# A two-layer hypergraph convolution on one core: z's first tile scaled ahead of v's last rounding, two squares on GpSimd, casts of H spread over z and q, another order of the sums and of q's pairs

## The chip, the core and the metric

The kernel runs on one NeuronCore of a Trainium2 chip. Its engines are TensorE (PE in the profile), VectorE (DVE), ScalarE (ACT), GpSimd (POOL) and SyncE (SP), which only issues transfers here. Each works through its own queue in program order, and they wait for each other by semaphores. The metric is the device time of one execution in microseconds (us); less is better.

## The reference

Eight graphs with 1024 nodes and 256 features each pass through two hypergraph convolutions and two normalisations.

```python
def hypergraph_conv(x, adj, W, b):
    H = (adj != 0).astype(x.dtype)
    w = adj.reshape(N, -1)[:, :C]
    xw = jnp.einsum('ncd,hd->nch', x, W)
    Dn = jnp.einsum('nce,ne->nc', H, w)
    Dn = jnp.where(Dn > 0, 1.0 / Dn, 0.0)
    Be = H.sum(axis=1)
    Be = jnp.where(Be > 0, 1.0 / Be, 0.0)
    m = Be[:, :, None] * jnp.einsum('nce,nch->neh', H, xw)
    out = Dn[:, :, None] * jnp.einsum('nce,neh->nch', H, m)
    return out + b
h = jax.nn.relu(hypergraph_conv(x, adj, W1, b1))
h = layer_norm(h, gamma, beta)
y = hypergraph_conv(h, adj, W2, b2)
x = _layernorm(x + (y + x), axis=-1)
```

adj is 8 x 1024 x 1024, W1 is 512 x 256, W2 is 256 x 512, all in float32.

## The kernel before

**Stages of one graph on TensorE.** Five products follow one another: u = H^T x (line 880), v = H (u/B) (line 887), z = W1 v with the bias (lines 943, 948, 959), q = W2 applied to relu(z) (line 992), p = H^T q (line 1001) and s = H (p/B) (line 1018). The two aggregations of u, v, p and s are 64 matmuls of 128x512 each. To keep float32's precision with the faster format, each value is split in a high part (rounded by ScalarE) and a rest (the difference, taken by GpSimd), and both are multiplied; u and p are read out by `scaled_lo` on ScalarE, `combine` into `whole` on VectorE, `mid[.., 0:D]` on ScalarE and `mid[.., D:2D]` on GpSimd (lines 323 to 333 and 459, 396 to 404 and 485).

**From v to z.** v has four groups g. VectorE reads each from its bank (`store_v`, line 625, into `v_bank`), ScalarE rounds it (`v_high`, line 344), GpSimd takes the rest (`v_low`, line 468), VectorE a mixed term (`mix_v`, line 631). z has T = 8 tiles t, four for each half h of the nodes. Each tile gets four matmuls (`z_main`), then ScalarE scales it in its bank and adds the bias (`scale_z`, line 359), then TensorE adds two matmuls (`z_mix`). z_mix(t) stands behind z_main(t + 2) in TensorE's queue (LAG = 2).

**From z to q.** VectorE takes the relu of each tile into `hidT` (`relu_z`, line 637). ScalarE squares it (`square_hidden`, line 373), and VectorE adds the four squares of a half in `sqsum` (`add_square`, lines 701 and 705). `square` has two buffers. When a half's sum is whole, ScalarE and GpSimd split it (`split_sum`, line 353, and line 473), TensorE sums it over the partitions (`sum_squares`, line 974), and VectorE picks the diagonals (`node_sums`, line 738) and adds epsilon (line 743). q's K = 8 tiles are taken in four pairs i. For each, VectorE forms the variance (lines 751 and 754), GpSimd raises it to the power -0.5 (`rstd`, line 477), VectorE scales q into `whole` (`store_q`, line 763), ScalarE rounds it and GpSimd takes the rest into `feat` (lines 388 and 481). p's matmuls wait for these parts, each k for its own.

**Work for the next graph, in VectorE's queue.** `set_h16` (line 509) turns one of eight tiles of adj into the zeros and ones of H in bfloat16; casts 0 to 3 stand before z's first relu, 4 and 5 among the relus, 6 and 7 in q's first two pairs. `row_sum` (line 527) forms D for a tile: 0 and 1 in q's last two pairs, 2 to 4 behind the last pair, 5 to 7 among p's combines. `residual` (line 693) prepares half of the output, once in each of q's first two pairs. `even_h` and `x_low` (lines 514 and 518) follow p.

**What sets the order.** It is written out by hand: each engine has its own function, and graph 0, a loop over graphs 1 to 6 and graph 7 run the same body. SyncE's queue loads adj as H's casts free its four slots, and the parts of x and the transposes of H behind `residual` and the last cast.

## Time and profile before

| what | us |
|---|---|
| median of 3 runs | 756.57 (754.37 to 756.96) |
| the profiled execution, its own time | 759.36 |
| its span, first to last instruction | 757.4 |
| TensorE busy | 711.9 (94%) |
| VectorE busy | 584.6 (77%) |
| ScalarE busy | 351.6 (46%) |
| GpSimd busy | 330.5 (44%) |
| mean granted clock of TensorE, share of full | 0.985 |

The span is 2.0 us under the profiled execution's own time, and the median of the runs 2.8 us under it. Busy TensorE means that matmuls were under way, not that they ran at their peak rate. The loop's six graphs look alike, so one of them, the fifth graph, from 403 to 495 us, is read row by row.

### The profile page before, as it was taken

What the parts mean: (1) busy time and instruction counts of PE and PEld (TensorE: products, weight loads), DVE (VectorE), ACT (ScalarE), POOL (GpSimd) and SP (SyncE); (2) the same over time, 40 slices, a digit from 0 to 9 for tenths busy, and PEclk for the clock granted to TensorE, in tenths of its full rate; (3) what the DMA queues carried; (4) which work ended last, traced back from release to release, by engine and by line L of the source; (5) the groups of instructions that cost most, each with busy time, mean ns of one, the idle gap of its engine ahead of it and who ended that gap; (6) DMA issues with size and microseconds to landing.
All of it is one profiled execution on the core that took longest, in us unless ns stands there. A gap on an engine that the chain in (4) does not pass through costs nothing.

```text
span 757.4 us, 10824 instructions
## 1 busy us (share of the span) xinstructions
PE 711.9 (94%) x3201; PEld 576.1 (76%) x3201; DVE 584.6 (77%) x1353; ACT 351.6 (46%) x704; POOL 330.5 (44%) x357
## 2 busy tenths in 40 slices
PE   8989899898998989989999889998899998999996
PEld 7777688786887768877788677886688776888875
DVE  4879778796787967879778787787787877777934
ACT  6434275243743337342382525726167152663444
POOL 0432563435533454525544254432645425454354
PEclk9999999999999999999999999999999999999999
DMA  8416801538014460146501573035630354011001
GB/s 301 179 30 193 200 23 29 168 84 222 0 28 166 104 201 0 28 166 141 164 0 47 170 145 137 0 85 165 137 111 0 121 154 113 0 29 57 1 0 56
DMA packets 88709, 74.90 MB, mean 99 GB/s; under 512 B 69224, under 2 KB 70128, under 8 KB 88688
## 3 DMA queue, kind: packets, MB, share of 16 engines
q1 hardware_dynamic: 88688, 74.64, 35.2%
q8 instruction: 11, 0.18, 0.1%
q14 instruction: 10, 0.08, 0.0%
HBM read 51.52 MB, written 8.42 MB: 79 GB/s over the span
## 4 chain that ended last, share of the span: by engine, by line
PE 52%; DVE 24%; POOL 10%; issue 5%; ACT 5%; DMA 3%; DVEq 0%; SPq 0%; POOLq 0%; ACTq 0%
PE bank L1018 14%; PE bank L880 13%; PE bank L1001 10%; PE bank L887 9%; POOL feat L481 6%; DVE H L509 3%; POOL rstd L477 3%; DVE resid L565 3%; DVE sqsum L705 2%; DVE whole L763 2%; DMA adj_sb<-in_adj 2%; DVE v_mix L631 2%; DVE diagonal L738 2%; DVE sqsum L701 2%; ACT square L373 2%
## 5 line engine op out<-in xcount | busy, mean ns | idle before, releaser
L1001 PE MATMUL bank<-feat,H 128*128 128x512 f32 x512 | 127.9, 400 | 19.1 <-POOL feat L481 19.1
L1001 PEld LDWEIGHTS bank<-feat,H 128*128 128x128 f32 x512 | 94.4, 188 | 49.6 <-POOL feat L481 31.2
L887 PE MATMUL bank<-HT,mid 128*128 128x512 f32 x512 | 118.1, 390 | 0.8 <-issue 0.8
L992 PE MATMUL bank<-w,hidT 128*128 128x257 f32 x512 | 115.2, 379 | 0.0
L1018 PE MATMUL bank<-mid,HT 128*128 128x512 f32 x496 | 114.3, 390 | 0.0
L887 PEld LDWEIGHTS bank<-HT,mid 128*128 128x128 f32 x512 | 95.9, 188 | 21.6 <-issue 1.6
L992 PEld LDWEIGHTS bank<-w,hidT 128*128 128x128 f32 x512 | 96.8, 189 | 15.2
L1018 PEld LDWEIGHTS bank<-mid,HT 128*128 128x128 f32 x496 | 92.6, 188 | 20.3 <-POOL mid L485 1.3
L880 PE MATMUL bank<-feat,H 128*128 128x512 f32 x448 | 102.7, 389 | 0.0
L880 PEld LDWEIGHTS bank<-feat,H 128*128 128x128 f32 x448 | 84.1, 188 | 17.4
L527 DVE CUSTOM_DVE_ANT_0 junk<-H,w_row 128x1024 f32<-128x1024 bf16 x64 | 81.6, 1275 | 15.3 <-POOL feat L481 12.3
L459 POOL TENSOR_TENSOR mid<-whole,mid 128x256 fp32r<-128x256 f32 x64 | 50.6, 800 | 91.4 <-ACT mid L333 91.4
L571 DVE SCALAR_TENSOR_TENSOR whole<-bank,binv,scaled_lo 128x256 f32<-128x256 f32 x128 | 60.8, 481 | 34.4 <-POOL mid L485 14.0
L485 POOL TENSOR_TENSOR mid<-whole,mid 128x256 fp32r<-128x256 f32 x64 | 60.4, 955 | 53.2 <-ACT mid L404 53.2
L388 ACT ACTIVATE feat<-whole 128x256 fp32r<-128x256 f32 x64 | 25.9, 417 | 115.4 <-DVE whole L763 115.4
L481 POOL TENSOR_TENSOR feat<-whole,feat 128x256 fp32r<-128x256 f32 x64 | 60.3, 963 | 43.5 <-ACT feat L388 43.5
L468 POOL TENSOR_TENSOR v_low<-v_bank,v_high 128x512 fp32r<-128x512 f32 x32 | 49.8, 1566 | 46.9 <-ACT v_high L344 46.9
L344 ACT ACTIVATE v_high<-v_bank 128x512 fp32r<-128x512 f32 x32 | 20.1, 632 | 104.5 <-DVE v_bank L625 104.5
L473 POOL TENSOR_TENSOR parts<-sqsum,parts 128x512 fp32r<-128x512 f32 x16 | 20.5, 1281 | 106.0 <-ACT parts L353 106.0
L637 DVE TENSOR_SCALAR hidT<-bank 128x512 f32<-128x512 f32 x64 | 43.7, 684 | 26.0 <-PE bank L959 25.9
L494 POOL TENSOR_TENSOR add_lo<-scaled_lo,resid 128x256 f32<-128x256 f32 x62 | 43.9, 740 | 43.0 <-ACT scaled_lo L416 38.3
L959 PE MATMUL bank<-v_mix,w_mix 128*128 128x512 f32 x128 | 42.0, 429 | 13.7 <-ACT bank L359 13.6
(97 smaller groups left out, 1090.8 us busy)
## 6 DMA issues: line engine op xcount, KB each, us to landing
adj_sb<-in_adj SPq DMA_DIRECT2D x64, 512.0 KB, 6.0
x_sb<-in_x SPq DMA_DIRECT2D x32, 256.0 KB, 3.8
out<-resid SPq DMA_DIRECT2D x31, 256.0 KB, 2.8
w_row<-in_adj SPq DMA_DIRECT2D x8, 512.0 KB, 4.0
dinv_row<-degrees SPq DMA_DIRECT2D x8, 512.0 KB, 5.0
HT<-H SPq DMA_TRANSPOSE x56, 4.0
w<-in_w2t SPq DMA_DIRECT2D x1, 512.0 KB, 6.0
w<-in_w1t SPq DMA_DIRECT2D x1, 512.0 KB, 5.8
```

Of the source, the lines that this page charges most:

```text
L459: nc.gpsimd.tensor_tensor(mid[:, j, D:2 * D], whole[:, j % 2, :], mid[:, j, 0:D].bitcast(F32), ALU.subtract).then_inc(u_lo, 1)
L468: nc.gpsimd.tensor_tensor(v_low[:, b, h * BANK:(h + 1) * BANK], v_bank[:, g, :], v_high[:, b, h * BANK:(h + 1) * BANK].bitcast(F32), ALU.s ...
L481: nc.gpsimd.tensor_tensor(feat[:, j, D:2 * D], whole[:, j % 2, :], feat[:, j, 0:D].bitcast(F32), ALU.subtract).then_inc(q_lo, 1)
L485: nc.gpsimd.tensor_tensor(mid[:, j, D:2 * D], whole[:, j % 2, :], mid[:, j, 0:D].bitcast(F32), ALU.subtract).then_inc(p_lo, 1)
L494: nc.gpsimd.tensor_tensor(add_lo[:, j % 2, :], scaled_lo[:, j % 2, :], resid[:, j, :], ALU.add).then_inc(s_resid, 1)
L527: nc.vector.tensor_tensor_reduce(out=junk[:], in0=H16[:, k, :], in1=w_row[:], scale=1.0, scalar=0.0, op0=ALU.mult, op1=ALU.add, accum_out= ...
L571: nc.vector.scalar_tensor_tensor(whole[:, j % 2, :], bank[:, 0:D], binv[:, j:j + 1], scaled_lo[:, j % 2, :], ALU.mult, ALU.add).then_inc(d ...
L880: mm = nc.tensor.matmul(banks[U_BANK[j]][:, :], H[:, k, j * P:(j + 1) * P], feat[:, k, :], start=(k == 0), stop=(k == K - 1))
L887: mm = nc.tensor.matmul(banks[g][:, :], mid[:, k, part * D + b * P:part * D + (b + 1) * P], HT[:, k, h * BANK:(h + 1) * BANK], start=(k == ...
L992: mm = nc.tensor.matmul(banks[Q_BANK[j]][:, 0:D + 1], hidT[:, b, j * P:(j + 1) * P], w2[:, b, :], start=(b == 0), stop=(b == HB - 1))
L1001: mm = nc.tensor.matmul(banks[P_BANK[j]][:, :], H[:, k, j * P:(j + 1) * P], feat[:, k, :], start=(k == 0), stop=(k == K - 1))
L1018: mm = nc.tensor.matmul(banks[S_BANK[j]][:, :], HT[:, k, j * P:(j + 1) * P], mid[:, k, :], start=(k == 0), stop=(k == K - 1))
```

## The change

- ScalarE scales z's tile 0 before it rounds v's last group; the seven other tiles follow as before.
- The squares of tiles 3 and 5 move from ScalarE to GpSimd (a multiplication of `hidT` with itself), behind `v_low` in its queue. The second one waits for the third sum of half 0, and both stand ahead of the splits of both halves' sums. VectorE's first sum of each half waits for two squares, by two semaphores.
- Casts of H: two before z's first relu in place of four, two among the relus, and one with each of q's four pairs.
- `node_sums(0)` moves ahead of the last two sums of squares. `node_sums(1)` moves from q's second pair to behind it.
- `residual(0)` stays in q's first pair; `residual(1)` moves from q's second pair to before the fourth's variance.
- Row sums 0 to 2 stand behind the last pair, 3 to 6 among p's combines (one each behind combines 3 to 6), and 7 behind `x_low`.
- TensorE's `sum_squares(1)` stands behind q's tile 4 in place of tile 3.

```diff
+POOL_SQUARES = (3, 5)
...
-                for g in range(G):
+                def high_v(g):
...
+                for g in range(G - 1):
+                    high_v(g)
...
                 def square_hidden(t):
                     h, b = t // HB, t % HB
+                    if t in POOL_SQUARES:
+                        return
...
-                for t in range(LAG + 1):
+                scale_z(0)
+                high_v(G - 1)
+                for t in range(1, LAG + 1):
                     scale_z(t)
...
+                for h in range(CH):
+
+                    t = POOL_SQUARES[h]
+                    b = t % HB
+                    pool.wait_ge(relu_set, n * T + t + 1)
+                    pool.wait_ge(sqsum_set, n * CH * (HB - 1) + 2 * h + 1)
+                    nc.gpsimd.tensor_tensor(square[:, b % 2, :], hidT[:, b, h * BANK:(h + 1) * BANK],
+                                            hidT[:, b, h * BANK:(h + 1) * BANK], ALU.mult).then_inc(square_pool, 1)
                 for h in range(CH):
                     pool.wait_ge(sum_hi, n * CH + h + 1)
...
                 if not last:
                     set_h16(n + 1, 0)
-                    set_h16(n + 1, 1)
                 if not first:
                     store_v(2)
                 if not last:
-                    set_h16(n + 1, 2)
-                    set_h16(n + 1, 3)
+                    set_h16(n + 1, 1)
                 mix_v(2)
...
+                    t = h * HB + b
+                    for i in ((t - 1, t) if b == 1 else (t,)):
+                        if i in POOL_SQUARES:
+                            dve.wait_ge(square_pool, n * CH + POOL_SQUARES.index(i) + 1)
...
+                variance(0)
+                residual(0)
+                store_q(0)
+                store_q(1)
+                if not last:
+                    set_h16(n + 1, 4)
+                variance(1)
+                if not last:
+                    set_h16(n + 1, 5)
+                store_q(2)
+                store_q(3)
+                node_sums(1)
+                variance(2)
+                if not last:
+                    set_h16(n + 1, 6)
+                store_q(4)
+                store_q(5)
+                residual(1)
+                variance(3)
+                if not last:
+                    set_h16(n + 1, 7)
+                store_q(6)
+                store_q(7)
                 dve.wait_ge(q_lo, n * K + K)
                 if not last:
-                    for k in range(2, 5):
+                    for k in range(3):
                         row_sum(n + 1, k)
...
-                    if not last and 4 <= j < 7:
-                        row_sum(n + 1, j + 1)
+                    if not last and 3 <= j < 7:
+                        row_sum(n + 1, j)
...
                         x_low(n + 1, i)
+                    row_sum(n + 1, 7)
...
                     if j == 1:
                         sum_squares(0)
+                    if j == PAIRS + 1:
+                        sum_squares(1)
                     if j == PAIRS:
-                        sum_squares(1)
                         pe.wait_ge(relu_set, (n + 1) * T)
```

ScalarE's queue at the turn from v to z in the loop, before. L344 rounds a group of v, L359 scales a tile of z, L373 squares one.

```order
L333 ACTIVATE mid<-whole 128x256 x2
L344 ACTIVATE v_high<-v_bank 128x512 x4
L359 ACTIVATE bank<-bank,b1col 128x512 x4
L373 ACTIVATE square<-hidT 128x512
L359 ACTIVATE bank<-bank,b1col 128x512
```

The same place after (L347 rounds, L365 scales, L381 squares):

```order
L336 ACTIVATE mid<-whole 128x256 x2
L347 ACTIVATE v_high<-v_bank 128x512 x3
L365 ACTIVATE bank<-bank,b1col 128x512
L347 ACTIVATE v_high<-v_bank 128x512
L365 ACTIVATE bank<-bank,b1col 128x512 x3
L381 ACTIVATE square<-hidT 128x512
```

One scaling moved ahead of the last rounding.

VectorE's queue from the relu of tile 5 to the node sums of half 0, before. L637 is the relu, L509 a cast of H, L701 and L705 are the sums of squares, L738 and L743 the node sums.

```order
L637 TENSOR_SCALAR hidT<-bank 128x512
L509 TENSOR_SCALAR H<-adj_sb 128x1024
L637 TENSOR_SCALAR hidT<-bank 128x512
L701 TENSOR_TENSOR sqsum<-square 128x512
L637 TENSOR_SCALAR hidT<-bank 128x512
L704 REGISTER_ALU
L705 TENSOR_TENSOR sqsum<-sqsum,square 128x512
...
L738 SCALAR_TENSOR_TENSOR diagonal,sumsq<-bank,ident 128x128 x4
L743 TENSOR_SCALAR meansq<-sumsq 128x4
```

The same place after, from the relus of tiles 4 and 5 (L655 relu, L723 and L727 sums, L734 and L739 node sums):

```order
L655 TENSOR_SCALAR hidT<-bank 128x512 x2
...
L727 TENSOR_TENSOR sqsum<-sqsum,square 128x512
L655 TENSOR_SCALAR hidT<-bank 128x512
...
L723 TENSOR_TENSOR sqsum<-square 128x512
L655 TENSOR_SCALAR hidT<-bank 128x512
L734 SCALAR_TENSOR_TENSOR diagonal,sumsq<-bank,ident 128x128 x4
L739 TENSOR_SCALAR meansq<-sumsq 128x4
...
L727 TENSOR_TENSOR sqsum<-sqsum,square 128x512
```

The cast is gone from here, and the node sums of half 0 moved ahead of the last two sums of squares.

VectorE's queue over p's combines (L571), before, with the row sums (L527) and the first `even_h` (L514):

```order
L571 SCALAR_TENSOR_TENSOR whole<-bank,binv,scaled_lo 128x256 x5
L522 REGISTER_ALU
L527 ISA junk,dsum<-H,w_row 128x1024
L527 ISA dsum 128x1
L571 SCALAR_TENSOR_TENSOR whole<-bank,binv,scaled_lo 128x256
...
L514 CAST H<-H 128x1024
```

The same place after (L589 combine, L545 row sum):

```order
L589 SCALAR_TENSOR_TENSOR whole<-bank,binv,scaled_lo 128x256 x4
L540 REGISTER_ALU
L545 ISA junk,dsum<-H,w_row 128x1024
L545 ISA dsum 128x1
L589 SCALAR_TENSOR_TENSOR whole<-bank,binv,scaled_lo 128x256
...
L532 CAST H<-H 128x1024
```

The first row sum among the combines stands behind the fourth of them, not the fifth, so there are four between the combines and not three.

## Rows read from the trace of the kernel before

**Rows 1.** The page, part 4: shares of the chain by engine

```profile
PE 52%; DVE 24%; POOL 10%; issue 5%; ACT 5%; DMA 3%; DVEq 0%; SPq 0%; POOLq 0%; ACTq 0%
```

**Rows 2.** The chain that ended last, 403 to 496: start, us, what

```profile
403.40 7.27 PE bank L887 x32
...
421.36 0.63 ACT v_high L344
...
457.15 9.14 PE bank L1001 x39
...
495.41 0.68 PE bank L887 x3
```

**Rows 3.** Busy time by window; behind DMA's share stands GB/s, ahead of it PEclk

```profile
423.50:426.80 3.30, 3.30 (x9) 2.59 (x8) 2.21 (x4) 1.40 (x3) 0.00 (x0) 0.50 0.55 223
427.00:431.00 4.00, 4.00 (x20) 3.25 (x19) 2.93 (x6) 3.45 (x6) 0.00 (x0) 1.00 0.00 1
```

**Rows 4.** Timeline of TensorE: start, us, engine, line, form, count [idle before <-releaser]

```profile
417.74 0.61 PE L943 MATMUL bank<-v_high,w_high 128*128 128x512 f32 x2
...
422.68 0.69 PE L959 MATMUL bank<-v_mix,w_mix 128*128 128x512 f32 x2 [2.06 <-ACT bank L359]
...
432.70 1.90 PE L992 MATMUL bank<-w,hidT 128*128 128x257 f32 x8
...
449.85 3.46 PE L1001 MATMUL bank<-feat,H 128*128 128x512 f32 x14 [1.23 <-POOL feat L481]
```

**Rows 5.** Timeline of ScalarE, the same stretch

```profile
418.95 0.64 ACT L344 ACTIVATE v_high<-v_bank 128x512 fp32r<-128x512 f32 x1 [6.91 <-DVE v_bank L625]
...
430.64 0.62 ACT L373 ACTIVATE square<-hidT 128x512 f32<-128x512 f32 x1
```

**Rows 6.** Timeline of VectorE, the same stretch

```profile
418.85 1.28 DVE L509 TENSOR_SCALAR H<-adj_sb 128x1024 bf16<-128x1024 f32 x2
...
420.65 0.67 DVE L625 TENSOR_TENSOR v_bank<-bank,dinv_row 128x512 f32<-128x512 f32 x1
423.41 0.69 DVE L637 TENSOR_SCALAR hidT<-bank 128x512 f32<-128x512 f32 x1 [2.09 <-PE bank L959]
...
433.80 1.24 DVE L701 TENSOR_TENSOR sqsum<-square 128x512 f32<-128x512 f32 x1
434.96 0.68 DVE L637 TENSOR_SCALAR hidT<-bank 128x512 f32<-128x512 f32 x1
...
438.11 1.23 DVE L743 TENSOR_SCALAR meansq<-sumsq 128x4 f32<-128x4 f32 x1
...
441.86 0.88 DVE L763 SCALAR_TENSOR_TENSOR whole<-bank,rstd,bw_row 128x256 f32<-128x256 f32 x2
```

**Rows 7.** Timeline of GpSimd, the same stretch

```profile
409.96 1.65 POOL L453 TENSOR_TENSOR rstd<-veps,half 128x8 f32<-128x8 f32 x1 [4.19 <-DVE veps L559]
...
419.67 2.19 POOL L468 TENSOR_TENSOR v_low<-v_bank,v_high 128x512 fp32r<-128x512 f32 x1 [5.24 <-ACT v_high L344]
...
433.22 1.27 POOL L473 TENSOR_TENSOR parts<-sqsum,parts 128x512 fp32r<-128x512 f32 x1 [9.88 <-ACT parts L353]
...
440.14 1.69 POOL L477 TENSOR_TENSOR rstd<-veps,half 128x2 f32<-128x2 f32 x1 [0.82 <-DVE veps L754]
...
449.76 0.69 POOL L477 TENSOR_TENSOR rstd<-veps,half 128x2 f32<-128x2 f32 x1
...
455.68 1.42 POOL L481 TENSOR_TENSOR feat<-whole,feat 128x256 fp32r<-128x256 f32 x2 [1.05 <-ACT feat L388]
```

**Rows 8.** Timeline of VectorE, p's combines

```profile
465.22 1.35 DVE L527 CUSTOM_DVE_ANT_0 junk<-H,w_row 128x1024 f32<-128x1024 bf16 x1
```

**Rows 9.** Timeline of GpSimd, p's combines

```profile
467.51 1.36 POOL L485 TENSOR_TENSOR mid<-whole,mid 128x256 fp32r<-128x256 f32 x1 [0.33 <-ACT mid L404]
...
470.89 0.83 POOL L485 TENSOR_TENSOR mid<-whole,mid 128x256 fp32r<-128x256 f32 x1 [0.33 <-ACT mid L404]
```

**Rows 10.** Timeline of VectorE, the last graph's last two sums of squares

```profile
708.19 1.49 DVE L705 TENSOR_TENSOR sqsum<-sqsum,square 128x512 f32<-128x512 f32 x2 [0.16 <-ACT square L373]
```

More of the change, by code:

```diff
@@ L175, in graph_kernel @@
         z_main_done, z_scaled = sem("z_main_done"), sem("z_scaled")
-        relu_set, square_set, sqsum_set = sem("relu_set"), sem("square_set"), sem("sqsum_set")
+        relu_set, sqsum_set = sem("relu_set"), sem("sqsum_set")
+        square_scalar, square_pool = sem("square_scalar"), sem("square_pool")
         sum_hi, sum_lo, sumsq_set, meansq_set = sem("sum_hi"), sem("sum_lo"), sem("sumsq_set"), sem("meansq_set")
@@ L764, in store_q @@
                                                    bw_row[:], ALU.mult, ALU.add).then_inc(q_whole, 1)
-                node_sums(0)
-                for i in range(PAIRS):
-                    variance(i)
-                    if i == 1:
-                        node_sums(1)
-                    if i < 2:
-                        residual(i)
-                    if not last and i < 2:
-                        set_h16(n + 1, 6 + i)
-                    elif not last:
-                        row_sum(n + 1, i - 2)
-                    store_q(2 * i)
-                    store_q(2 * i + 1)
+                relu_z(0)
+                mix_v(3)
+                relu_z(1)
+                if not last:
+                    set_h16(n + 1, 2)
+                relu_z(2)
+                dve.wait_ge(v_low_set, (n + 1) * G)
+                dve.wait_ge(v_mix_set, (n + 1) * G)
+                add_square(0, 1)
+                relu_z(3)
+                if not last:
+                    set_h16(n + 1, 3)
+                add_square(0, 2)
+                relu_z(4)
+                relu_z(5)
+                add_square(0, 3)
+                relu_z(6)
+                add_square(1, 1)
+                relu_z(7)
+                node_sums(0)
+                add_square(1, 2)
+                add_square(1, 3)
+                if not first:
+                    for i in range(PAIRS):
+                        dve.wait_ge(y_out[i], 16 * n)
+                variance(0)
[11 more added lines that the diff above has]
+                variance(2)
+                if not last:
+                    set_h16(n + 1, 6)
[3 more added lines that the diff above has]
+                variance(3)
+                if not last:
+                    set_h16(n + 1, 7)
+                store_q(6)
+                store_q(7)
                 dve.wait_ge(q_lo, n * K + K)
                 if not last:
-                    for k in range(2, 5):
+                    for k in range(3):
                         row_sum(n + 1, k)
```

30 lines of the change are left out of this document (4 added, 26 removed).

## The prediction

> **What bounds the kernel now.** I read the chain that ended last first. TensorE holds 52% of it, VectorE 24% and GpSimd 10% [rows 1]: the kernel is bound by TensorE in some stages and by its helpers in others. The loop's period is 495.41 - 403.40 = 92.0 us, and within it the chain is on TensorE from the start of p's last 39 matmuls at 457.15 to half of v. From 421.36, v's last rounding, to 457.15 it goes through ScalarE, VectorE and GpSimd [rows 2]. So the stage from z to p's start decides.
>
> TensorE loses time in two places there. Its timeline shows z's first `z_mix` at 422.68 after 2.06 us of idle, released by the scaling of tile 0 [rows 4]. Behind that the windows show the lower clock, 0.50 of full (1.2 GHz) from 423.5 to 426.8, and 1.00 again from 427 [rows 3]. q starts at 432.70, so z takes 15.0 us [rows 4]. 32 of v's matmuls take 7.27 us, 0.227 each [rows 2]; z's 48 would take 10.9 at that rate. So z loses 4.1 us per graph. The second loss is in p, which waits for GpSimd's rests of q: 1.23 us before 449.85 [rows 4], and again in the next two pairs, until the last part releases 39 matmuls (9.14 us) at 457.15 [rows 2].
>
> **Scaling ahead of rounding, and two casts later.** ScalarE's row of 418.95 ends at 419.6, and the next rounding starts only at 421.36, when VectorE has stored v's last group [rows 2, 5]. That group stands at 420.65 behind two casts of 1.28 us together and a `mix_v` [rows 6]. z_main(0) is issued by 418.6, so the scaling fits in ScalarE's gap and tile 0 is ready before TensorE wants it at 420.5. With casts 2 and 3 gone from before it, v's last group is stored about 1.0 us earlier (the `mix_v` waits for the rounding), and tiles 1 and 2 are scaled by 421.5 and 422.1, in time too. GpSimd's third `v_low` took 2.19 us where the splits, of the same shape, take 1.27 [rows 7]: it waited for VectorE's cast and mix. Now one cast less is there, and the fourth ends near 422.3, ahead of z_main(4)'s need at 422.7. z runs without a gap, so at the full clock, and ends near 428.7: **4.1 us earlier on TensorE.**
>
> **The chain from z to q** must follow, and this is where I expect part of it to stay. Walking VectorE's queue with a relu or sum at 0.61 us from start to start: the first relu moves from 423.41 [rows 6] to 421.1, a gain of 2.3. Between it and the relu of tile 7 stand the same kinds of work as before, two casts among them. New is that the third sum waits for GpSimd's square. ScalarE's square takes 0.62 us [rows 5]; no row shows one on GpSimd. Its bounds are 1.27 (a subtraction of the same shape, also from two inputs [rows 7]) and 2.19 (the same with its wait for VectorE); below 1.27 there is no row for 512 columns. I take 1.27 plus the wait for one cast and one sum, since these stand next in VectorE's queue: tile 3's square starts at 426.1 and ends at 428.4. Sum (0,3) then ends at 429.2, tile 5's square at 430.5. Sum (1,1) and the split of half 0, queued behind that square on GpSimd, now want the same port. The rows of before show the price: the same sum took 1.24 beside the split of 1.27, ending 0.55 after it [rows 6, 7]. So sum (1,1) ends at 432.3, and relu 7, which stands behind it, starts there in place of 434.96 [rows 6]: a gain of 2.7.
>
> Trainium skill, "SBUF — State Buffer", section "Who interferes with whom": VectorE and GpSimd share one pair of ports, an exclusive lock. The trace agrees, by these rows, and 438.11 too, where epsilon on 4 columns took 1.23 beside a split.
>
> From relu 7 to `store_q(0)` took 441.86 - 434.96 = 6.9 us [rows 6]. Now: relu 0.6, node sums and epsilon 1.1 (no split is under way then, so the 1.23 goes), two sums 1.2, variance 0.5, thus 435.7. But the split of half 1 becomes ready at 436.0 and finds `residual(0)` in its way until 436.7 (its 1.1 us is what stretched the first power from 0.69 to 1.69 before [rows 7]), ends at 438.0, and only then can GpSimd raise the first pair, 0.7 more. `store_q(0)` starts near 438.7, 6.4 after the relu: **a gain of 3.2 at q.** TensorE meanwhile idles about 1.5 us before `sum_squares(0)`, since half 0's split ends at 431.8; q would then end at 445.3, and p has to wait for its parts anyway, which covers this even if the clock fell there.
>
> **q's pairs.** From `store_q(0)` to the last part took 457.15 - 441.86 = 15.3 us. One step without conflict is 0.5 store, 0.4 rounding, two rests of 0.71 together 1.42, 0.7 power [rows 6, 7], with hand-overs 3.1. Before, `residual` or a row sum of 1.2 held the port in each. Now casts of 0.6 do, two in the first step (4.0), node sums and one in the second (4.4), `residual(1)` and one in the third (4.5). These and the last pair's 2.4 make 15.3 again. No gain, no loss: q's last part lands at 454.0, **3.1 us earlier**, and p's 39 matmuls follow as before.
>
> **p's combines.** Three row sums still come first. But the row sum now behind combine 3 puts one more in the chain that makes the parts of s, k = 4 to 7. Each row sum beside a rest takes 1.35, each rest 1.36 [rows 8, 9]. Working that forward, the rest for k = 7, which ended at 470.89 + 0.83 = 471.7 [rows 9], ends at 472.7; s's 26th matmul, which needs it, is due at 466.3 + 25 x 0.227 = 472.0. The slack before was so at most 0.3, and less with the hand-over. So s stalls about **1.0 us, a loss** per graph, with bounds 0 (if q gains less than TensorE's share, VectorE is ahead) and 1.4 (the row sum whole). Row sum 7 is covered: u wants the first residual at 481.7, it comes by 480. Casts later in q delay the slots' reloads and the transposes of H by 4 us; both are wanted some 20 us later, so nothing.
>
> **The sum.** Six loop graphs at -3.1 + 1.0 = -2.1 give -12.6. Graph 0 has no such stall in z; two casts fewer ahead of its first relu are mostly eaten by the squares: -0.5 + 1.0 = +0.5. The last graph has no casts and hardly a stall, but gets the squares. Its last sum, at 709.68 before [rows 10], comes at 711.1; the node sums' new place gives back 0.9, and `residual(1)` costs 0.8: +1.2. In all -12.6 + 0.5 + 1.2 = -10.9 us: span 746.5, the profiled execution 748.5. The median of the runs stands 2.8 us under the profiled execution's 759.36; against the median of 756.57 that is **745.7 us**.
>
> **Rivals.** (a) The helpers follow better: the port goes to GpSimd in the right moments, tile 3's square ends 0.9 earlier, q's steps stay near 3.6, and s doesn't stall. Then a loop graph gains 3.5 to 4.2, and with the two ends' 1.7 the time is 733 to 737. For: GpSimd had the port first at 433.22 and 438.11 [rows 6, 7]. Against: at 419.67 it waited for two instructions of VectorE on end [rows 6, 7]. (b) The gain is given back on the sums: tile 3's square loses to sum (0,2) and the cast at both ends (0.9), `residual` delays the split fully (0.6); a loop graph gains 2.1 - 1.5 = 0.6, and -3.6 + 1.7 gives 754.7, no change. Trainium skill, "Perfetto Trace Analysis", section "Optimizing Scalar/DVE Operations": it says that moving work between VectorE and GpSimd may not help because of the shared port; by that rule this rival would be the case, though here the work comes from ScalarE, which no row shows waiting for a port. (c) Slower: GpSimd's multiplication is a slower routine than its subtraction. Prices on GpSimd do hang on the operation: the power takes 0.69 for 2 columns and 1.65 for 8 [rows 7]. Both squares stand on the chain, so each us more in one square costs 0.85 + 1.0 = 1.85 per graph. The gain of 2.1 is gone at a square of 2.4 us; at 3.5 us the 2.2 more cost 4.1, a loop graph loses 2.0, and with the two ends (+1.7, and 4.1 more in each) the time is 756.6 + 12 + 1.7 + 8.2 = 778. (d) The change doesn't do what it says, so that z still stalls: only if tile 0's scaling were late, and it has 0.9 us of room; then 757 to 760.
>
> **Chances and range.** Forecast 0.48 (741 to 750), (a) 0.18, (b) 0.20, (c) 0.09, (d) 0.05. The range of 8 in 10 takes in the likelier half of (a) and all of (b): 735 to 757. About 0.5%, 3.8 us, is what a measurement of this kernel can tell from no change. Faster by more: the forecast, (a) and a third of (b), 0.73. Within: the rest of (b) and half of (d), 0.15. Slower: (c) and the rest, 0.12.
>
> **What would show it.** Right: no idle before z's first mix, clock 1.00 through z, q's start 10.9 to 11.2 us after z's; a square on GpSimd of 1.3 to 2.3 us; sum (1,1) stretched; `store_q(0)` 21 us behind z's start (24.1 before); an idle near 1 us in s before k = 7; a period of 89.9. Wrong: a square above 2.4 us, a lower clock anywhere in z, q's pairs under 3.6 us each, or s without a gap.

## The result and the profile after

| what | before | after |
|---|---|---|
| median of 7 runs each, us | 756.57 (754.35 to 758.74) | 751.78 (750.93 to 752.43) |
| the profiled execution, its own time | 759.36 | 751.42 |
| its span | 757.4 | 749.4 |
| period of the loop's fifth graph | 92.0 | 90.4 |

The ratio is 0.9935, with an interval of 0.9917 to 0.9954: 4.8 us faster, where 10.9 were forecast. The time is inside the range, 6.1 us from the predicted one.

The page of the kernel after, its busy times and part 4, answers to [rows 1]:

```profile
PE 705.1 (94%) x3201; PEld 571.9 (76%) x3201; DVE 589.6 (79%) x1353; ACT 343.8 (46%) x688; POOL 358.0 (48%) x373
...
PE 47%; DVE 20%; POOL 17%; issue 10%; ACT 4%; DMA 1%; DVEq 0%; POOLq 0%; SPq 0%; ACTq 0%
```

GpSimd's share of the chain rose from 10% to 17%, "issue" from 5% to 10%, and TensorE's fell from 52% to 47%. The chain runs less over TensorE than it did: z got shorter, and more of the chain is now on GpSimd.

The timeline of TensorE after, same graph, with z's start at 412.65, answers to [rows 4]. Columns are those of [rows 4].

```profile
412.65 0.61 PE L977 MATMUL bank<-v_high,w_high 128*128 128x512 f32 x2
...
415.37 0.62 PE L993 MATMUL bank<-v_mix,w_mix 128*128 128x512 f32 x2
...
423.65 1.90 PE L1027 MATMUL bank<-w,hidT 128*128 128x257 f32 x8
427.05 0.73 PE L1008 MATMUL bank<-parts,ones 128*128 128x512 f32 x2 [1.51 <-POOL parts L491]
...
449.49 9.14 PE L1036 MATMUL bank<-feat,H 128*128 128x512 f32 x39 [0.20 <-POOL feat L499]
458.47 5.99 PE L1053 MATMUL bank<-mid,HT 128*128 128x512 f32 x25
465.09 9.14 PE L1053 MATMUL bank<-mid,HT 128*128 128x512 f32 x39 [0.64 <-POOL mid L503]
```

The first `z_mix` (L993) has no idle ahead of it, and z takes 423.65 - 412.65 = 11.0 us. Then three waits on GpSimd follow, and each was forecast: 1.51 us before half 0's sum, the waits for q's parts, and a new stall in s, behind 25 of its matmuls.

Windows after, of the end of z and of one place in p of the second graph, answer to [rows 3]; the columns are those of [rows 3].

```profile
418.40:421.70 3.30, 3.30 (x16) 2.73 (x15) 3.30 (x7) 3.00 (x5) 0.70 (x1) 1.00 0.44 115
175.80:179.10 3.30, 3.30 (x8) 2.14 (x8) 1.47 (x3) 0.88 (x3) 1.43 (x2) 0.50 1.08 208
```

The granted clock is 1.00 (2.4 GHz) in z now. Apart from the last few us of the span, where the trace before has it too, the level of 0.50 (1.2 GHz) is left at three places of the execution, near 175.8, 356.7 and 537.6, in p of the second, fourth and sixth graph. In the fourth p takes 18.84 us and s 15.15, in the fifth 18.40 and 15.59: both pairs make 33.99, so it costs nothing while s has its stall.

The timeline of VectorE after answers to [rows 6]:

```profile
416.02 0.69 DVE L655 TENSOR_SCALAR hidT<-bank 128x512 f32<-128x512 f32 x1 [0.81 <-PE bank L993]
...
421.34 1.53 DVE L727 TENSOR_TENSOR sqsum<-sqsum,square 128x512 f32<-128x512 f32 x1
...
425.81 1.73 DVE L723 TENSOR_TENSOR sqsum<-square 128x512 f32<-128x512 f32 x1 [0.55 <-POOL square L487]
427.47 0.68 DVE L655 TENSOR_SCALAR hidT<-bank 128x512 f32<-128x512 f32 x1
...
431.12 1.22 DVE L709 SCALAR_TENSOR_TENSOR resid<-x_sb,b_row 128x1024 f32<-128x1024 f32 x1
434.16 0.88 DVE L759 SCALAR_TENSOR_TENSOR whole<-bank,rstd,bw_row 128x256 f32<-128x256 f32 x2 [1.81 <-POOL rstd L495]
```

And GpSimd's, which answers to [rows 7]:

```profile
421.00 1.32 POOL L487 TENSOR_TENSOR square<-hidT 128x512 f32<-128x512 f32 x1 [3.74 <-DVE hidT L655]
424.74 1.04 POOL L487 TENSOR_TENSOR square<-hidT 128x512 f32<-128x512 f32 x1 [2.42 <-DVE sqsum L727]
425.74 1.26 POOL L491 TENSOR_TENSOR parts<-sqsum,parts 128x512 fp32r<-128x512 f32 x1
431.44 2.02 POOL L491 TENSOR_TENSOR parts<-sqsum,parts 128x512 fp32r<-128x512 f32 x1 [4.45 <-ACT parts L359]
433.44 0.69 POOL L495 TENSOR_TENSOR rstd<-veps,half 128x2 f32<-128x2 f32 x1
...
464.24 0.80 POOL L503 TENSOR_TENSOR mid<-whole,mid 128x256 fp32r<-128x256 f32 x1 [0.34 <-ACT mid L414]
```

Four things are to be read here. A square on GpSimd costs 1.04 us alone and 1.32 beside a cast. Sum (0,2), which adds the square of half 0's third tile (counted from 0), took 1.53 us at 421.34 in place of 0.69: the square had begun 0.34 us before it, and the sum ended 0.55 after the square. Sum (1,1) at 425.81 waited 0.55 us for the second square, found the split of half 0 going, and took 1.73. And the split of half 1 at 431.44 stood behind `residual(0)`, so it took 2.02 us and the power came after it; `store_q(0)` waited 1.81 us for that power.

Where the time went, by the starts of each stage's first matmul in the fifth graph (us); for e2 and g2, whose fifth graph has a lower clock in p, the nearest without one (f1 has none without). u and v take 14.51 each in every kernel. The last columns are the distances of `relu_z(7)` and `store_q(0)` from z's start, and the median of all runs. The rows under "after" are the experiments below.

| kernel | z | q | p | s | period | relu 7 | store_q(0) | median |
|---|---|---|---|---|---|---|---|---|
| before | 14.96 | 14.87 | 18.56 | 14.61 | 92.0 | 17.2 | 24.1 | 756.57 |
| after | 11.00 | 16.42 | 18.40 | 15.59 | 90.4 | 14.8 | 21.5 | 751.78 |
| e1_scale_first | 12.33 | 14.85 | 18.56 | 14.61 | 89.4 | 14.6 | 21.5 | 742.48 |
| f2_scale_first_casts | 11.00 | 15.67 | 18.58 | 14.64 | 88.9 | 14.1 | 21.0 | 738.98 |
| f4_scale_first_pool_squares | 12.35 | 16.50 | 18.54 | 14.61 | 91.0 | 16.3 | 23.2 | 755.21 |
| f3_change_no_scale_first | 12.32 | 16.42 | 18.39 | 15.60 | 91.7 | 16.1 | 22.8 | 759.34 |
| e2_scalar_squares | 11.00 | 15.54 | 18.31 | 15.56 | 89.4 | 13.9 | 20.5 | 745.02 |
| e3_row_sums_late | 11.01 | 16.42 | 18.38 | 14.62 | 89.4 | 14.8 | 21.5 | 745.72 |
| f1_scalar_squares_rows_late | 11.01 | 15.54 | 18.62 | 14.51 | 88.7 | 13.9 | 20.5 | 740.43 |
| g3_change_split_between_squares | 11.00 | 17.09 | 18.55 | 15.62 | 91.3 | 15.7 | 22.4 | 758.57 |
| g2_change_late_node_sums | 11.00 | 16.58 | 18.53 | 15.60 | 90.7 | 14.8 | 21.8 | 754.45 |
| g1_casts_early_node_sums | 11.00 | 16.37 | 18.00 | 14.61 | 89.0 | 14.1 | 21.1 | 739.86 |
| g4_residual_behind_stores | 11.00 | 15.83 | 17.57 | 14.61 | 88.0 | 14.1 | 20.1 | 734.18 |

### The profile page after: what moved, and what is told of

Same layout as the page of the kernel before. It is cut to its first block, busy times and chain, and to the rows that moved or that the text cites. A ratio compares the mean times of both kernels' runs of the same rounds, so it can differ in the third digit from the quotient of the medians.

```text
span 749.4 us, 10864 instructions
## 1 busy us (share of the span) xinstructions
PE 705.1 (94%) x3201; PEld 571.9 (76%) x3201; DVE 589.6 (79%) x1353; ACT 343.8 (46%) x688; POOL 358.0 (48%) x373
## 4 chain that ended last, share of the span: by engine, by line
PE 47%; DVE 20%; POOL 17%; issue 10%; ACT 4%; DMA 1%; DVEq 0%; POOLq 0%; SPq 0%; ACTq 0%
PE bank L921 15%; PE bank L914 14%; PE bank L1053 9%; POOL feat L499 7%; POOL rstd L495 3%; POOL mid L503 3%; DVE sqsum L727 3%; DVE junk L545 3%; DVE sqsum L723 3%; POOL parts L491 2%; PE bank L982 2%; DVE whole L759 2%; PE bank L977 2%; DVE hidT L655 2%; DVE diagonal L734 2%
## 5 line engine op out<-in xcount | busy, mean ns | idle before, releaser
L1036 PE MATMUL bank<-feat,H 128*128 128x512 f32 x512 | 131.5, 410 | 16.5 <-POOL feat L499 16.5
L1036 PEld LDWEIGHTS bank<-feat,H 128*128 128x128 f32 x512 | 97.6, 193 | 47.5 <-POOL feat L499 28.3
L1053 PE MATMUL bank<-mid,HT 128*128 128x512 f32 x496 | 116.3, 392 | 3.4 <-POOL mid L503 3.4
L914 PE MATMUL bank<-feat,H 128*128 128x512 f32 x448 | 102.7, 389 | 0.0
L914 PEld LDWEIGHTS bank<-feat,H 128*128 128x128 f32 x448 | 84.1, 188 | 17.4
L545 DVE CUSTOM_DVE_ANT_0 junk<-H,w_row 128x1024 f32<-128x1024 bf16 x64 | 85.4, 1334 | 14.9 <-POOL feat L499 12.5
L469 POOL TENSOR_TENSOR mid<-whole,mid 128x256 fp32r<-128x256 f32 x64 | 50.5, 797 | 88.4 <-ACT mid L336 85.6
L503 POOL TENSOR_TENSOR mid<-whole,mid 128x256 fp32r<-128x256 f32 x64 | 66.9, 1056 | 53.5 <-ACT mid L414 53.5
L589 DVE SCALAR_TENSOR_TENSOR whole<-bank,binv,scaled_lo 128x256 f32<-128x256 f32 x128 | 60.9, 481 | 28.0 <-ACT scaled_lo L326 9.9
L478 POOL TENSOR_TENSOR v_low<-v_bank,v_high 128x512 fp32r<-128x512 f32 x32 | 47.6, 1497 | 43.3 <-ACT v_high L347 43.3
L512 POOL TENSOR_TENSOR add_lo<-scaled_lo,resid 128x256 f32<-128x256 f32 x62 | 45.8, 768 | 43.1 <-ACT scaled_lo L426 38.4
L347 ACT ACTIVATE v_high<-v_bank 128x512 fp32r<-128x512 f32 x32 | 20.2, 632 | 93.5 <-DVE v_bank L643 93.5
L759 DVE SCALAR_TENSOR_TENSOR whole<-bank,rstd,bw_row 128x256 f32<-128x256 f32 x64 | 28.0, 480 | 40.0 <-POOL rstd L495 40.0
L527 DVE TENSOR_SCALAR H<-adj_sb 128x1024 bf16<-128x1024 f32 x64 | 44.6, 698 | 10.1 <-DMA adj_sb<-in_adj 10.1
L414 ACT ACTIVATE mid<-whole 128x256 fp32r<-128x256 f32 x64 | 26.6, 416 | 54.1 <-DVE whole L589 54.1
```

Source lines behind the costliest of these rows:

```text
L469: nc.gpsimd.tensor_tensor(mid[:, j, D:2 * D], whole[:, j % 2, :], mid[:, j, 0:D].bitcast(F32), ALU.subtract).then_inc(u_lo, 1)
L478: nc.gpsimd.tensor_tensor(v_low[:, b, h * BANK:(h + 1) * BANK], v_bank[:, g, :], v_high[:, b, h * BANK:(h + 1) * BANK].bitcast(F32), ALU.s ...
L503: nc.gpsimd.tensor_tensor(mid[:, j, D:2 * D], whole[:, j % 2, :], mid[:, j, 0:D].bitcast(F32), ALU.subtract).then_inc(p_lo, 1)
L512: nc.gpsimd.tensor_tensor(add_lo[:, j % 2, :], scaled_lo[:, j % 2, :], resid[:, j, :], ALU.add).then_inc(s_resid, 1)
L545: nc.vector.tensor_tensor_reduce(out=junk[:], in0=H16[:, k, :], in1=w_row[:], scale=1.0, scalar=0.0, op0=ALU.mult, op1=ALU.add, accum_out= ...
L589: nc.vector.scalar_tensor_tensor(whole[:, j % 2, :], bank[:, 0:D], binv[:, j:j + 1], scaled_lo[:, j % 2, :], ALU.mult, ALU.add).then_inc(d ...
```

## The experiments

Two theories stood against each other after the result. By the first, the gain of z is kept and two parts of the change eat half of it: the squares on GpSimd and the row sum behind combine 3. By the second, TensorE's stall in z was worth little by itself, since the helpers set q's end anyway. All twelve kernels ran beside the kernel before (medians 756.34, 756.06 and 756.21 in three sets).

**b0_again.** The kernel before, unchanged, for the trace of another execution.

> The kernel before, unchanged, to see how much single executions of it differ. Theory A (the profiled execution of before, 757.4 us of span, was a slow one of its kind, since z's stall and the lower clock behind it do not cost the same in each execution): the median here is 754 to 757 and a second trace shows a span of 752 to 756, with a loop period under 92.0 us or a start stage over 1 us shorter. Theory B (the profile was typical): the span is 757 again, with z at 15.0 us in all six loop graphs.

The median was 755.62 (751.54 to 759.06), the traced execution's span 754.38, 3.0 us under that of the first trace. So theory A holds. It differs in two places: the start up to the first z is 1.3 us shorter (48.54 against 49.86), and one graph is 1.6 us shorter (90.35 against 92.0). Windows of this kernel, at z's stall in the second and the third graph:

```profile
144.00:147.40 3.40, 1.99 (x9) 1.68 (x10) 1.31 (x3) 2.66 (x5) 1.85 (x2) 1.00 0.86 319
236.20:239.40 3.20, 3.20 (x9) 2.46 (x8) 1.45 (x3) 1.59 (x3) 0.21 (x1) 0.50 0.68 279
```

In the first of them TensorE's timeline has the same idle, and no lower clock behind it:

```profile
145.41 0.70 PE L959 MATMUL bank<-v_mix,w_mix 128*128 128x512 f32 x2 [2.06 <-ACT bank L359]
```

So the same 2.06 us of idle brings the clock of 0.50 in most graphs and not in all, at a price of 90.35 against 91.97 = 1.6 us each time. The 12 runs of this kernel differ by 7.5 us; with the idle cut, five runs of e1 differ by 1.3 and twelve of f4 too.

**e1_scale_first.** The kernel before with the scaling of tile 0 ahead of the last rounding, and nothing else.

```diff
-                for g in range(G):
+                def high_v(g):
...
+                for g in range(G - 1):
+                    high_v(g)
...
+                scale_z(0)
+                high_v(G - 1)
-                for t in range(LAG + 1):
+                for t in range(1, LAG + 1):
```

> Before, with nothing changed but ScalarE's order: z's tile 0 is scaled ahead of the rounding of v's last group. If z's stall is the whole gain of the change: z 11 to 12.5 us without the lower clock, q up to 1.5 us longer, and 4 to 9 us less in all (748 to 752). If the gain needs the two casts behind the stores too: the third and fourth group of v come as late as before, tile 1's scaling waits for the rounding, an idle of 0.5 to 1 us stays in z, and less than 3 us is gained.

The median was 742.48, ratio 0.9827 (0.9806 to 0.9847): 13.9 us faster, more than any theory gave and 9.3 us faster than the whole change. TensorE's timeline and a window over all of z:

```profile
414.06 0.73 PE L964 MATMUL bank<-v_mix,w_mix 128*128 128x512 f32 x2 [0.57 <-ACT bank L362]
...
421.53 1.91 PE L997 MATMUL bank<-w,hidT 128*128 128x257 f32 x8
```

```profile
409.00:421.60 12.60, 11.90 (x51) 9.02 (x50) 10.96 (x19) 9.13 (x16) 4.02 (x2) 1.00 0.58 197
```

With all four casts in place z still waits for the scaling of tiles 1 and 2, but briefly, and the clock stays at 1.00 in all graphs of the loop. z gives back 2.6 us, and q stays at 14.85: the relus come 2.6 us earlier with the banks (relu 7 at 14.6 behind z's start, 17.2 before), and everything behind them moves along. 14.6 is the very place at which the prediction had put relu 7, with three more edits in the sum. The second theory falls here.

The 2.6 us have two parts, and b0_again's trace parts them. Its one graph with the idle of 2.06 us and the full clock has a z of 13.33 us, the others 14.94. So 1.6 us of the gain is the lower clock that doesn't come any more, and 13.33 - 12.33 = 1.0 is the shorter wait itself.

**e2_scalar_squares.** The changed kernel with all squares back on ScalarE.

```diff
-POOL_SQUARES = (3, 5)
+POOL_SQUARES = ()
...
-                for h in range(CH):
+                for h in range(len(POOL_SQUARES)):
```

> The changed kernel with all eight squares on ScalarE. If GpSimd's squares cost on the chain (both stretch a sum of VectorE, 1.53 and 1.73 us in place of 0.69, and the second holds the split of half 0 back by 1.1 us): q's first store comes 0.8 to 1.5 us sooner behind z's start, the idle before the first sum over partitions goes from 1.5 to under 0.5 us, and the kernel takes 742 to 747. If ScalarE's queue is the tighter one and the squares are better away from it: the same as the changed kernel or up to 3 us more.

745.02, ratio 0.9856 (0.9832 to 0.9879). As expected: `store_q(0)` 0.97 us sooner behind z's start, q 0.9 shorter, s unchanged; only the idle before the first sum over partitions fell to 0.62 us and not under 0.5. VectorE's timeline shows that its sum (1,1) waits here too, for ScalarE's square:

```profile
333.22 1.27 DVE L723 TENSOR_TENSOR sqsum<-square 128x512 f32<-128x512 f32 x1 [0.68 <-ACT square L381]
```

In the changed kernel the two squares on GpSimd cost 751.78 - 745.02 = 6.8 us.

**e3_row_sums_late.** The changed kernel with no row sum behind combine 3; 3 to 5 stand behind combines 4 to 6, and 6 behind `x_low`.

```diff
-                    if not last and 3 <= j < 7:
-                        row_sum(n + 1, j)
+                    if not last and 4 <= j < 7:
+                        row_sum(n + 1, j - 1)
...
+                    row_sum(n + 1, 6)
```

> The changed kernel with one row sum taken from p's combines (none behind combine 3) and put behind x_low, so that two stand there. If s's stall (0.6 us before its 26th matmul, 15.6 us for s in place of 14.6) comes from that row sum: s takes 14.6 to 14.8 us and the kernel 745 to 747. Against it: the second row sum behind x_low delays the first residual beyond u's start, and u waits 0.3 to 1 us; then nothing is gained.

745.72, ratio 0.9866 (0.9842 to 0.9890), as expected. s has no gap any more; TensorE's timeline shows its 64 matmuls in one row:

```profile
455.33 14.78 PE L1054 MATMUL bank<-mid,HT 128*128 128x512 f32 x64
```

The place of one row sum costs 751.78 - 745.72 = 6.1 us. By the two traces it is 1.0 in the graphs whose p has no lower clock, and 0.4 to 0.9 in the three that have one: without the stall in s behind it, that clock is on the path.

**f1_scalar_squares_rows_late.** Both edits, e2's and e3's, in the changed kernel.

> The changed kernel with both edits: all squares on ScalarE, and one row sum from p's combines put behind x_low. If GpSimd's squares (1.0 us per loop graph) and s's stall (1.0) are separate costs: a loop period of 88.4 to 88.6 us and 736 to 739 in all, under the kernel with the scaling alone (742.5). If they stand for the same wait, as they would when the helpers' chain merely shifts its end: 89.4 and 744 to 745.

740.43, ratio 0.9795 (0.9776 to 0.9813): 11.35 us under the changed kernel, where the two parts alone make 6.8 + 6.1 = 12.8, and 1.4 over the range of the first expectation. The lower clock in p now comes in every graph of the loop. TensorE's timeline and the window behind the wait:

```profile
262.85 12.57 PE L1037 MATMUL bank<-feat,H 128*128 128x512 f32 x47 [0.71 <-POOL feat L499]
```

```profile
263.20:266.40 3.20, 3.20 (x9) 2.41 (x8) 1.08 (x3) 0.81 (x2) 1.68 (x3) 0.50 0.97 220
```

p takes 18.62 us here and 18.31 in e2's graph without the lower clock. As in e3, with s no longer waiting, such a stretch is on the path: it costs some 0.24 us a graph (88.67 against 90.43 - 1.0 - 1.0), 1.4 in six. That accounts for the miss of the expectation, which had no lower clock in it, and not for the 1.5 us by which the parts do not add up: three of e3's own graphs paid for such a stretch too. By the traces the six loop graphs give 5.9 us in e2, 4.7 in e3 and 10.5 here, so inside the loop the two edits do add up. What is missing lies in the start, in the first graph and in the distance of the traces from their medians. The two costs are separate.

**f2_scale_first_casts.** e1 with its casts moved: two before z's first relu, and casts 2 to 5 among the relus.

```diff
-                    set_h16(n + 1, 1)
...
-                    set_h16(n + 1, 2)
-                    set_h16(n + 1, 3)
+                    set_h16(n + 1, 1)
...
-                    set_h16(n + 1, 4)
+                    set_h16(n + 1, 2)
...
+                if not last:
+                    set_h16(n + 1, 3)
...
+                if not last:
+                    set_h16(n + 1, 4)
```

> Before, with the scaling of tile 0 ahead and casts 2 and 3 of H moved from before z's first relu to behind relus 1 and 3 (cast 4 behind relu 4, cast 5 as before); q's part as before. If the idle of 1.3 us left in z with the scaling alone matters for the end: z 11.0 us, a period of 88.0 to 88.9, 733 to 739. If VectorE's queue in z is what counts, where the same casts stand either way: z 11.0 but q longer by as much, a period of 89.2 to 89.6, 741 to 744.

738.98, ratio 0.9774 (0.9758 to 0.9791). z is down to 11.00; of those 1.3 us a graph keeps 0.5, since q grows to 15.67. The moved casts are worth 742.48 - 738.98 = 3.5 us.

**f3_change_no_scale_first.** The changed kernel with tile 0 scaled behind the last rounding, as before.

```diff
-                scale_z(0)
                 high_v(G - 1)
-                for t in range(1, LAG + 1):
+                for t in range(LAG + 1):
```

> The changed kernel with the old order of scaling and rounding on ScalarE. If that order alone carries the gain (13.9 us when done alone): 760 to 766, with z's idle near 1 us (v's last group is stored 1.1 us sooner than before) and the lower clock in some graphs. If the casts' new place already removes most of the stall: 752 to 756, near the changed kernel.

759.34, ratio 1.0050 (1.0034 to 1.0066), between the two expectations: without the scaling ahead the change is a loss of 3.3 us, and the scaling is worth 759.34 - 751.78 = 7.6 in it. TensorE's timeline:

```profile
419.93 0.70 PE L992 MATMUL bank<-v_mix,w_mix 128*128 128x512 f32 x2 [1.05 <-ACT bank L365]
```

The idle is half as long as in [rows 4], as the casts are fewer, and the clock is 1.00 through z in all graphs. So here the scaling ahead saves only the wait, 1.3 us a graph (91.74 - 90.43), and in e1 it saved the lower clock as well. That is why the same edit has two prices, 7.6 and 13.9.

**f4_scale_first_pool_squares.** e1 with tiles 3 and 5 squared on GpSimd, by the change's own code; all else as before.

```diff
+POOL_SQUARES = (3, 5)
...
+                for h in range(CH):
+                    t = POOL_SQUARES[h]
+                    b = t % HB
+                    pool.wait_ge(relu_set, n * T + t + 1)
+                    pool.wait_ge(sqsum_set, n * CH * (HB - 1) + 2 * h + 1)
+                    nc.gpsimd.tensor_tensor(square[:, b % 2, :], hidT[:, b, h * BANK:(h + 1) * BANK],
+                                            hidT[:, b, h * BANK:(h + 1) * BANK], ALU.mult).then_inc(square_pool, 1)
```

> Before, with the scaling of tile 0 ahead and the squares of tiles 3 and 5 on GpSimd; casts, sums and q as before. If the squares on GpSimd cost what they cost in the changed kernel: 1.0 us per loop graph over the scaling alone, a period of 90.4 and 749 to 751. If they cost only beside the cast behind relu 3 and the early node sums: under 0.3 us per graph, 742 to 745.

755.21, ratio 0.9987 (0.9975 to 0.9998). The squares alone cost 755.21 - 742.48 = 12.7 us and undo nearly all that the scaling gave; 1.65 of it in each loop graph (relu 7 at 16.25 behind z's start against 14.58), 1.8 in graph 0 and 1.25 in the last. That was more than expected. GpSimd's timeline, then VectorE's:

```profile
425.31 1.04 POOL L487 TENSOR_TENSOR square<-hidT 128x512 f32<-128x512 f32 x1 [3.54 <-DVE hidT L655]
428.85 1.34 POOL L487 TENSOR_TENSOR square<-hidT 128x512 f32<-128x512 f32 x1 [2.51 <-DVE hidT L655]
430.15 1.26 POOL L491 TENSOR_TENSOR parts<-sqsum,parts 128x512 fp32r<-128x512 f32 x1
```

```profile
425.33 1.56 DVE L729 TENSOR_TENSOR sqsum<-sqsum,square 128x512 f32<-128x512 f32 x1 [0.20 <-ACT square L381]
...
430.23 1.73 DVE L725 TENSOR_TENSOR sqsum<-square 128x512 f32<-128x512 f32 x1 [0.33 <-POOL square L487]
431.88 0.68 DVE L655 TENSOR_SCALAR hidT<-bank 128x512 f32<-128x512 f32 x1
```

In e1 sum (0,2) took 0.69 us and sum (1,1) 1.23, without a wait and beside the split alone:

```profile
422.63 1.23 DVE L706 TENSOR_TENSOR sqsum<-square 128x512 f32<-128x512 f32 x1
```

Here they take 1.56 and 1.73, and the second waits 0.33 for its square: 0.87 + 0.50 + 0.33 = 1.7, which is what relu 7 slips. The squares are short; what is dear is what they do to VectorE, which has no slack here. In the changed kernel the same comparison, against e2, gives less, since VectorE waits 0.68 us for ScalarE's square there and 0.55 for GpSimd's here. Sum (0,2) costs 0.85 more, sum (1,1) 0.46 more, and shorter waits take some 0.4 back, which leaves the 0.9 of relu 7 (14.82 against 13.94).

**g3_change_split_between_squares.** The changed kernel with half 0's split between the two squares in GpSimd's queue.

```diff
                 for h in range(CH):
-
                     t = POOL_SQUARES[h]
...
-                for h in range(CH):
```

> The changed kernel with GpSimd's split of half 0 between its two squares, not behind both. If the squares cost by holding the split back in GpSimd's queue (the idle of 1.51 us before the first sum over partitions): that idle falls under 0.7 us and the period to 89.9 or less, 748. If they cost by keeping VectorE's sums waiting (for the result and for the port): the second square now comes 1.3 us or more later, sum (1,1) with it, and the period grows to 91 to 91.8, 755 to 760.

758.57, ratio 1.0032 (1.0020 to 1.0043), 6.8 us worse than the changed kernel. GpSimd's timeline:

```profile
429.59 1.26 POOL L489 TENSOR_TENSOR parts<-sqsum,parts 128x512 fp32r<-128x512 f32 x1 [3.09 <-ACT parts L359]
430.81 1.04 POOL L486 TENSOR_TENSOR square<-hidT 128x512 f32<-128x512 f32 x1
```

The split starts only 0.3 us sooner behind z's start (429.59 - 416.83 = 12.8, and 425.74 - 412.65 = 13.1 in the changed kernel), since ScalarE's high part isn't there before. The square of tile 5, for which VectorE's sum (1,1) stands waiting with relu 7 behind it, comes 1.9 us later (13.98 against 12.09), and relu 7 0.8. So the order that the change has is the better one, and the cost of the squares is not the place of the split.

**g2_change_late_node_sums.** The changed kernel with `node_sums(0)` behind the last sum of squares.

```diff
-                node_sums(0)
                 add_square(1, 2)
                 add_square(1, 3)
+                node_sums(0)
```

> The changed kernel with the node sums of half 0 back behind the last two sums of squares. My working of the change gave them 0.9 us per graph in the change's favour: then this one has a period of 91.3 and takes 757 to 759. If the split then only waits at another place: 90.4 as the changed kernel, 751 to 753.

754.45, ratio 0.9969 (0.9957 to 0.9981). The early node sums are worth 754.45 - 751.78 = 2.7 us, 0.33 a graph, between the two expectations. What they save is partly lost on GpSimd: here the split of half 1 takes 1.27 us, clear of `residual(0)`, and in the changed kernel 2.02, since the sums end later and the residual has begun.

**g1_casts_early_node_sums.** f2 with `node_sums(0)` ahead of the last two sums of squares.

```diff
                 relu_z(7)
+                node_sums(0)
                 add_square(1, 2)
                 add_square(1, 3)
-                node_sums(0)
```

> The kernel with the scaling ahead and the casts moved (739.0 us, period 88.85), and node sums of half 0 ahead of the last two sums of squares, squares all on ScalarE. If that order gives back the 1.1 us that epsilon on 4 columns waits for the second split: q's first store 0.7 to 1.1 us sooner, a period of 87.8 to 88.2, 732 to 735. If the split of half 1, which then comes out beside residual, waits instead: no change, 738 to 740.

739.86, ratio 0.9781 (0.9768 to 0.9795): 0.9 us slower than f2, not faster. GpSimd's timeline shows both sides of the port at work:

```profile
425.91 2.02 POOL L478 TENSOR_TENSOR parts<-sqsum,parts 128x512 fp32r<-128x512 f32 x1 [4.36 <-ACT parts L356]
427.90 1.14 POOL L482 TENSOR_TENSOR rstd<-veps,half 128x2 f32<-128x2 f32 x1
```

The split that `residual(0)` holds up takes 2.02 us again and eats more than the earlier node sums had given. The second expectation holds.

**g4_residual_behind_stores.** g1 with each `residual` one pair of q later (`residual(0)` behind the stores of the first pair), and with one row sum fewer in q, so that every later one moves by one place and the last stands behind `x_low`.

```diff
-                    if i < 2:
-                        residual(i)
+                    if 1 <= i < 3:
+                        residual(i - 1)
...
-                    elif not last:
-                        row_sum(n + 1, i - 2)
+                    elif not last and i == 3:
+                        row_sum(n + 1, 0)
...
-                    for k in range(2, 5):
+                    for k in range(1, 4):
...
-                        row_sum(n + 1, j + 1)
+                        row_sum(n + 1, j)
...
+                    row_sum(n + 1, 7)
```

> The kernel of the scaling ahead, the casts moved and the early node sums, with each residual one pair later, row sums 0 alone in the last pair, 1 to 3 behind it, 4 to 6 in p's combines and 7 behind x_low. If residual holds the port from the split of half 1 and the first power, as in the profile (1.69 us in place of 0.69): q's first store comes about 1 us sooner again and s doesn't stall, a period of 86.8 to 87.6, 725 to 731. If the residual just takes its 1.2 us from the next pair: 88, 732 to 735.

734.18, ratio 0.9703 (0.9690 to 0.9717): the fastest of all, 22.0 us under the kernel before and 17.6 under the changed one. With a period of 88.0 us it is the second expectation that came; the first had hoped for 87.6 or less. GpSimd's timeline:

```profile
422.85 1.49 POOL L478 TENSOR_TENSOR parts<-sqsum,parts 128x512 fp32r<-128x512 f32 x1 [4.36 <-ACT parts L356]
424.30 0.69 POOL L482 TENSOR_TENSOR rstd<-veps,half 128x2 f32<-128x2 f32 x1
...
430.48 2.49 POOL L486 TENSOR_TENSOR feat<-whole,feat 128x256 fp32r<-128x256 f32 x2 [2.36 <-ACT feat L393]
```

The split takes 1.49 in place of 2.02 and the power 0.69 in place of 1.14, so `store_q(0)` comes 1.0 us sooner, and q's parts end 0.9 sooner (35.4 us behind z's start against 36.3). The rests of the second pair still take 2.49 us for two, against 1.43 undisturbed: `residual(1)` now runs beside them, where in g1 it was a row sum (2.46 for the two there). So what was gained is the first pair's.

## Why the prediction was right and wrong

**Right, by the traces.** z: no idle, clock 1.00, 11.00 us (10.9 forecast). The first relu at 3.4 us behind z's start (3.4 forecast). The square of tile 3 begins where it was put, 8.35 us behind z's start (426.1 - 417.74 = 8.4). `sum_squares(0)` idles 1.51 us (1.5). q's pairs take 449.49 - 434.16 = 15.3 us (15.3). s stalls 15.59 - 14.61 = 1.0 us (1.0), and e3 shows that the row sum behind combine 3 is its whole cause. Graph 0, the loop's graphs and the last graph went in the directions forecast.

**The terms that were mis-sized.** 751.78 - 745.7 = 6.1 us, in parts:

- The helpers' walk from z's start to `store_q(0)`, "a gain of 3.2 at q": the gain was 24.12 - 21.51 = 2.6. Relu 7 came 14.82 us behind z's start and not 14.6, and `store_q(0)` 6.69 us behind relu 7, not 6.4. A loop graph gained 92.0 - 90.43 = 1.55 and not 2.1. Six of them: 3.3 us.
- Graph 0 lost 1.0 and not 0.5, the last graph 1.8 and not 1.2: 1.1 us. This was not taken apart to the end: with the squares back on ScalarE (e2) graph 0 still takes 93.0 us, the last 64.8.
- The change was summed from one trace and set against the median: "The median of the runs stands 2.8 us under the profiled execution's 759.36; against the median of 756.57 that is" 745.7. By b0_again, what stood over the median in that trace was 1.3 us of start and a lower clock in one more graph, at z's idle (1.6). The start was chance, and that part of the shift did come: the traced execution after starts 1.46 us sooner. The clock's part could not come, since the change takes that idle away: its cost was counted as a gain in all six graphs and taken off again with the shift. With the 0.36 by which the execution after stands under its own median this makes 2.8 - 1.5 + 0.4 = 1.7 us.

3.3 + 1.1 + 1.7 = 6.1.

Two steps of the prediction failed therefore. The larger is the helpers' walk, whose end was 0.55 us early in each graph of the loop; the other is the shift from the trace to the median. In the walk the order at the port was wrong at tile 3's square. The prediction let the square wait for a cast and a sum (1.27 + 1.0 us). It waited only for the cast, and took 1.32 in all; sum (0,2) was the one that waited and took 1.53, with two relus and sum (0,3) behind it, on which tile 5's square hangs. That square was 0.2 us shorter than its price and ended 0.4 late all the same. So two errors partly cancelled: squares priced too long, and a blocked sum that was not priced at all. The price of a blocked sum itself held: in every trace of this case such a sum ended 0.54 to 0.55 us behind GpSimd's instruction, as [rows 6, 7] had shown. From relu 7 on, VectorE's steps up to `residual(0)` took 3.65 us where 3.4 were added up, and the split and the power moved with it.

**What no sum of the whole could show.** The prediction priced the edits as one walk, and so did not see that one of them alone gives nearly three times the gain of the whole. Priced one at a time on the chip:

| edit | alone or on what | us |
|---|---|---|
| tile 0 scaled ahead | on the kernel before (e1) | -13.9 |
| the same | in the changed kernel (f3) | -7.6 |
| squares on GpSimd | on e1 (f4) | +12.7 |
| the same | in the changed kernel (e2) | +6.8 |
| row sum behind combine 3 | in the changed kernel (e3) | +6.1 |
| casts moved out from before z | on e1 (f2) | -3.5 |
| early `node_sums(0)` | in the changed kernel (g2) | -2.7 |
| the same | on f2 (g1) | +0.9 |
| `residual` later, fewer row sums in q | on g1 (g4) | -5.7 |

The price of an edit depends on what else is in the kernel, so these don't add up to the change. `node_sums(1)` behind q's second pair, `residual(1)` before the fourth variance and the casts spread over q have no price of their own. They and other places of the row sums are what parts f1 (740.43) from g1 (739.86), 0.6 us together.

Of the rivals, (b) had named the right place, the gain given back on the sums and on `residual`, and too large a price (754.7); by its account tile 3's square would lose the port to sum (0,2), and it was the sum that lost it; (c), the slow multiplication, is refuted by 1.04 us, which is under both bounds that were taken for it (the two powers that it was argued from, 0.69 and 1.65 us, differ in their columns and not in the operation); (a) did not come, but g4 (734.18) lies in its range of 733 to 737, with the squares off GpSimd. (d) is refuted by z. Against (b) the prediction had put that here the work comes from ScalarE, "which no row shows waiting for a port"; that is true of ScalarE and beside the point, since VectorE pays. The Trainium skill, "Perfetto Trace Analysis", section "Optimizing Scalar/DVE Operations", says that a move between VectorE and GpSimd may not help, as they share a port. The trace of f4 agrees and goes further: the move from ScalarE to GpSimd costs 12.7 us.

**Still open.** Which engine is given the port when both wait was seen both ways (GpSimd at 421.00 in the changed kernel, VectorE at 419.67 in [rows 7]) and was not tested by itself. Nor were the losses of graph 0 and of the last graph taken apart.

## What to carry to other kernels

When a change has several edits, price each by itself against the same trace, and ask of each whether its engine is the one that waits: a helper with slack of its own (ScalarE here) isn't relieved by handing work to one that shares a port with the busiest helper. Where two engines share a port, write down for each blocked pair which of them starts first, and charge the other what is left of the first one's length. And do not carry the distance of a trace from its median over to a kernel from which the cause of the spread has been taken.

## What was unexpected of the hardware

- The same idle of 2.06 us brought the granted clock of 0.50 for some 3 us in all six loop graphs of one execution and in five of another, whose remaining one stayed at 1.00. The idle of 1.05 us in z (f3) brought none, and f1's waits in p, the last of 0.71, brought it in every graph of the loop. A forecast of what happens behind such an idle has two outcomes, here 1.6 us apart.
- A square of 128x512 on GpSimd, both inputs the same tensor, took 1.04 us; a subtraction of two tensors of that shape 1.27. Whether the multiplication or the single input makes it was not tested.
- An instruction that waited at the port ended less than its own length after the other's end, on both engines. VectorE's sums, 0.69 us long, ended 0.54 to 0.55 after GpSimd's instruction. GpSimd's split, 1.27 long, ended 1.1 after VectorE's: 431.12 + 1.22 = 432.34 for `residual(0)`, 433.46 for the split that it delayed.
